# Late key stores behind the y loads, and scores eight tiles ahead, in a two-layer attention and expert kernel on one core

## The chip, the cores and the metric

The kernel runs on one core of one Trainium2 chip. The metric is the device time of one execution in microseconds, the median of several runs of the same kernel. The engines are named as in the profile: PE is TensorE, DVE is VectorE, ACT is ScalarE, POOL is GpSimd and SP is SyncE; PEld is TensorE's weight load, and a q behind a name is that engine's own instruction queue, from which DMAs are issued too.

## The reference, cut to what matters

4096 tokens (64 sequences of 64) of width 128 go through two layers. Each layer adds a gated attention against a context, and then a mixture of eight experts with two experts a token.

```python
x = x + jnp.tanh(g_xattn[0]) * _L0_xattn_ref(_layernorm(x), ctx_1024, ...)   # pooled queries and keys
x = x + jnp.tanh(g_ffn[0]) * _L0_ffn_ref(_layernorm(x), ...)                 # top 2 of 8 experts, relu
x = x + jnp.tanh(g_xattn[1]) * _L1_xattn_ref(_layernorm(x), ctx_1024, mask, ...)
x = x + jnp.tanh(g_ffn[1]) * _L1_ffn_ref(_layernorm(x), ...)                 # sorted pairs in 8 chunks, gelu

def _L1_xattn_ref(q_in, mem, mem_mask, Wq, Wk, Wv, Wo):                      # 16 heads of 8, 64 x 64 a sequence
    q = _split_heads(q_in @ Wq.T)
    k = _split_heads(mem @ Wk.T)
    v = _split_heads(mem @ Wv.T)
    scores = jnp.einsum('bhqd,bhkd->bhqk', q, k) / jnp.sqrt(jnp.float32(D_HEAD))
    scores = jnp.where(mem_mask, scores, -jnp.inf)
    attn = jax.nn.softmax(scores, axis=-1)
    out = jnp.einsum('bhqk,bhkd->bhqd', attn, v)
    ...
    return out @ Wo.T
```

## The kernel before

Each engine has its own instruction stream, written out by hand, and semaphores order the streams against each other. The tokens stand in X as 32 tiles of 128, in 8 chunks of 4 tiles and 4 pairs of chunks.

The time runs through seven stages. From 0 to about 216 us the first attention and the first layer's routing are computed; the keys of the second attention are computed here too, into k16, as two float16 parts (a high and a low one). From 216 to 396 us come the first experts: 40 tiles of 256 gathered rows, in rounds of 8 (XS_LEAD), each tile's rows loaded by SP and its results scattered into the DRAM tensor ys by POOL. From 396 to 480 us the results are added to X, normed, and turned into the queries of the second attention. The loop of the second attention takes from 480 to 660 us, the rest of the second routing to 742, the second experts to 850, and the last additions and stores the rest.

**Keys and queries through DRAM.** A chunk's key or query parts are stored to k_parts or q_parts in DRAM by parts_store (L598 to L601), three stores of 128 KB a chunk, with the head group r as the outermost dimension of the destination. SP stores keys 0 to 3 before the first experts, and keys 4 to 7 (keys_stored) at the end of its part of the first experts, behind the last row loads. Then it issues the eight loads of results (y_load, L665), 512 KB each; the last two reuse buffers and wait for the first combined chunks. Then come rows of ones into q3 and k3 (L672, L674) and the mask. For every chunk of queries it then stores the parts, and in between loads the first chunks' parts (load, L686 to L693, and load_blocks). k16 shares its memory with qmask, q3 and xnT1, so that whoever writes these has to wait for key stores. The semaphores qk_out[0] and qk_out[1] count the stores of even and odd chunks.

**From results to queries.** POOL adds the two rows of every token in place (L549, y_sum), and DVE adds the sum to X (combine, L1287). DVE norms a pair of chunks (L1292 to L1310, into XN). PE transposes (L994), ACT copies the transposed chunk to xnT1 (L1209), PE projects it and computes the router's logits, ACT writes the high part (L1212) and DVE the low part (L1590).

**The loop.** All engines run over g from G0 = -LEAD - 2 to NT + 10. In step g PE does scores_by_key(g) (keys against queries, the maxima subtracted inside the matmul), scores(g + LEAD) (queries against keys, only for the maxima), weigh(g - 2), heads_transposed(g - 3) and project_heads(g - 4). DVE reduces scores to maxima (L1716) and, once a chunk, makes nmax16 of them (L1722, L1725, L1287); PE transposes that (L1094), ACT copies it (L1244), and it goes to DRAM (max_rows, L442) and back into qmask (L445). For chunk 0 ACT issues store and read itself, the read behind its copies of the first transformed values (L1257); for the others SP does in load_max. PE transforms a chunk's values at g = 4k - 2. ACT takes exponentials (L1223, L1227), and POOL computes the low part of the probabilities (L555). Transposes of maxima, transformed values and the routing's ranks share bank 7 of the PSUM. load(c + 2) is issued by SP in the loop over chunks and waits for the scores by key of the chunk whose k3 buffer it takes.

**Second experts.** POOL gathers the first tiles' rows from xs (head_gathered, L570) and the rows where two experts share a tile (fixs, L577); HEAD0 says how many heads are gathered before the fixs. SP waits for the fixs before it stores them (L747) and goes on to its row loads.

Of the kernel before, what the change touches and what calls it, by code (L numbers as in the profile page):

```python
# [11 lines left out]
ALU = mybir.AluOpType  # L12
# [15 lines left out]
CT_TILES = 4  # L28
CHUNK = CT_TILES * P
NC = NTOK // CHUNK  # L30
# [22 lines left out]
MASKED = -60000.0  # L53
STORED = 32
HEAD = 6
HEAD0 = 5
YCOLS = 1024
XS_LEAD = 8

# [8 lines left out]
def build(nc, A, out):  # L68

    ctx = ExitStack()  # L70
    with ctx:
# [3 lines left out]
        def sem(name):  # L75
            return ctx.enter_context(nc.semaphore(name))
# [219 lines left out]
               ("stored", XS_LEAD), ("biased", 1))}  # L296
        rounds = [TILES[l] // XS_LEAD for l in range(2)]
        before = [0, rounds[0]]
        y_sum = sem("y_sum")
        x_ff = [sem(f"x_ff{l}") for l in range(2)]  # L300
        xn3, x3t_ps, x3t_sb = sem("xn3"), sem("x3t_ps"), sem("x3t_sb")
        qk_ps, qk_hi, qk_lo = sem("qk_ps"), sem("qk_hi"), sem("qk_lo")
        qk_out = [sem(f"qk_out{u}") for u in range(2)]
        mask_rows, mask_T, mask_sb, mask_out = (sem(f"mask_{k}") for k in ("rows", "T", "sb", "out"))
        blank, xnT1_read = sem("blank"), sem("xnT1_read")
        ones_in = sem("ones_in")
# [102 lines left out]
        DE, DEE = D + E, D + 2 * E  # L409
        PART_STORES = 3 * 16  # L410
        QK_LOADS = 3 + HG
        LEAD = 6
        LAST_LO = 5
        G0, G1 = -LEAD - 2, NT + 10
        BANK_RANK = (6, 7)
# [36 lines left out]
        def _(pool):  # L452
# [90 lines left out]
                    scatter(0, c, terms=(k,))  # L543
            experts(0)

            for c in range(NC):
                rows, s_, value = y_slot(0, c)
                pool.wait_ge(s_, value)
                g.tensor_tensor(rows[:, :, 0, :], rows[:, :, 0, :], rows[:, :, 1, :], ALU.add).then_inc(y_sum, 1)  # L549
            for step in range(NT + 16):  # L550
                if step < NT - LAST_LO:
                    pool.wait_ge(p_hi, step + 1)
# [44 lines left out]
        def _(sp):  # L597
# [30 lines left out]
            def keys_stored(c):  # L628
                sp.wait_ge(qk_lo, c + 1)
                parts_store(1, c, k16[:, c, :, :], qk_out[c % 2])  # L630
# [14 lines left out]
            def experts(l):  # L645
                def step(i, q):
                    wait(sp, ff["stored"][q], (i + before[l]) * STORED)
                    load_rows(sp, l, i * XS_LEAD + q, q)

                for q in range(0 if l == 0 else HEAD, XS_LEAD):  # L650
                    step(0, q)
                with sp.Fori(1, rounds[l]) as i:
                    for q in range(XS_LEAD):
                        step(i, q)
                if l == 0:
                    for c in range(NC // 2, NC):
                        keys_stored(c)
                for q in range(XS_LEAD):
                    sp.wait_ge(ff["stored"][q], STORED * (before[l] + rounds[l]))

# [6 lines left out]
            experts(0)  # L667
            for c in range(NC):
                y_load(0, c)
            for u in range(2):  # L670
                sp.wait_ge(qk_out[u], PART_STORES * (NC // 2))
            sp.dma_start(q3[96:97, :, :, :].rearrange("p u r n -> p (u r n)").rearrange("p (m n) -> p m n", n=P),  # L672
# [44 lines left out]
            for c in range(NC):  # L717

                sp.wait_ge(qk_lo, NC + c + 1)
                parts_store(0, c, q16[c], qk_out[c % 2])  # L720
                if c in (1, 2):
                    sp.wait_ge(qk_out[c - 1], PART_STORES * (NC // 2 + 1))
                    if c == 1:
                        sp.wait_ge(mask_out, 16)
                        sp.wait_ge(ones_in, 32)
                    load(c - 1)
                elif c in (3, 4):
                    load_blocks(c - 3)
            for c in range(NC):
                if c >= 2:  # L730
                    load_blocks(c)
                if c >= 1:
                    load_max(c)
                else:
                    for u in range(2):
                        sp.wait_ge(qk_out[u], PART_STORES * NC)
                if c + 2 < NC:
                    load(c + 2)
                w1_load(c)
# [17 lines left out]
        def _(pe):  # L757
# [314 lines left out]
            for g in range(G0, G1):  # L1072
                if 0 <= g < NT:
                    if g == 0:
                        pe.wait_ge(qk_lo, 2 * NC)
                    scores_by_key(g)
                if 0 <= g + LEAD < NT:
                    scores(g + LEAD)
                if g == -LEAD:
                    query(NP - 1)  # L1080
                if 0 <= g - 2 < NT:
                    weigh(g - 2)
                if 0 <= g - 3 < NT:
                    heads_transposed(g - 3)
                if 0 <= g - 4 < NT:
                    project_heads(g - 4)

                k = chunk_at(g, 3 - LEAD)
                if k is not None:
                    pe.wait_ge(n_ready, k + 1)  # L1090
                    before_rank = (g - 15) // 8 + 1
                    if before_rank >= 1:
                        pe.wait_ge(rt[1]["rank_read"], before_rank)
                    t.transpose(PS[:, 7, 0:P // 2].bitcast(F16), nmax16.rearrange("p k n -> p (k n)"), ident16[:])\  # L1094
                        .then_inc(nT_ps, 1)
                k = chunk_at(g, -2)
                if k is not None:
                    pe.wait_ge(nT_sb, k + 1)
                    for s in range(CT_TILES):
                        T = k * CT_TILES + s  # L1100
                        ins = mm(PS[:, 7, s * D:(s + 1) * D], ctT[:, T * P:(T + 1) * P], wv1T)
                    ins.then_inc(v9_ps, 1)
                for k in route_at("rank", g):
                    pe.wait_ge(v9_lo, min(2 * k + 5, NC))
                    route_rank(1, k)
            route_total(1)
            experts(1)
# [2 lines left out]
        def _(act):  # L1110
# [87 lines left out]
                             bc(zrow[:, 0:2 * D], 1, HG * HG * CHUNK // (2 * D)), ACT.Copy).then_inc(s_, 1)  # L1198

            for u in range(2):  # L1200
                act.wait_ge(qk_out[u], PART_STORES * (NC // 2))
            for u in range(2):
                blanked(qmask[:, u, :, :, :], q_blank)
            for p in range(NP):
                for c in (2 * p, 2 * p + 1):
                    act.wait_ge(x3t_ps, c + 1)
                    if c >= 2:
                        act.wait_ge(xnT1_read, c - 1)
                    a.activation(xnT1[:, c % 2, :], PS[:, BANK_X3[c % 2], :], ACT.Copy).then_inc(x3t_sb, 1)  # L1209
                for c in (2 * p, 2 * p + 1):  # L1210
                    act.wait_ge(qk_ps, NC + c + 1)
                    a.activation(q16[c][:, 0, :], PS[:, BANK_Q[c % 2], :], ACT.Copy, scale=QK_SCALE[0])\  # L1212
                        .then_inc(qk_hi, 1)
# [63 lines left out]
        def _(dve):  # L1277
# [363 lines left out]
            def combine(l, c):  # L1641
                rows, s_, value = y_slot(l, c)
                x = X[:, tiles(c), 0:D]
                if l == 0:
                    dve.wait_ge(y_sum, c + 1)
                else:
                    dve.wait_ge(s_, value)
                    link(tt(x, x, rows[:, :, 1, :], ALU.add))
                tt(x, x, rows[:, :, 0, :], ALU.add).then_inc(x_ff[l], 1)

            dve.wait_ge(x1_done, NC)
# [25 lines left out]
            for g in range(G0, G1):  # L1677
# [61 lines left out]
                    route_pack(1, c)  # L1739
                k = chunk_at(g, 3)  # L1740
                if k == 0:
                    for u in range(2):
                        dve.wait_ge(qk_out[u], PART_STORES * NC)
                if k is not None:
                    split_w1(1, w1raw1, k)
            route_table(1)
# [51 lines left out]
```

## Time and profile before

| | |
|---|---|
| median of 3 runs | 875.65 us (875.63 to 877.15) |
| the profiled execution | 883.09 us, its span 881.3 us |
| mean granted TensorE clock | 0.751 of full speed |
| busy share of the span | PE 61%, PEld 49%, DVE 53%, ACT 30%, POOL 45% |
| DMA | 76.42 MB, mean 87 GB/s |

The profiled execution is one run with the profiler on; its rows are microseconds from the start of the span. The difference of 7.44 us between its time and the median has to be kept in mind where a time worked out from its rows is held against the runs. In a timeline, consecutive instructions of one line and tile form one row, with their count; in brackets stands the engine's idle time before the row, and what ended it.

### The profile page before, as it was taken

How to read it: one execution, taken by the hardware profiler on the slowest of the kernel's cores; microseconds unless marked ns; L12 is line 12 of the kernel's file. 1: busy time of each engine (PE TensorE's matmuls, PEld its weight loads, DVE VectorE, ACT ScalarE, POOL GpSimd, SP SyncE). 2: the span in 40 equal slices, each digit the busy share in tenths (PEclk: the TensorE clock that was granted, in tenths of full speed). 3: DMA queues.
4: the chain of work that ended last, by engine and by line, in shares of the span. 5: the costliest groups of instructions: out<-in, count | busy, mean ns of one | idle time of the engine just before them, and what ended most of it. 6: DMA issues, size and time to landing. Idle time of an engine off the chain costs nothing.

```text
span 881.3 us, 15772 instructions
## 1 busy us (share of the span) xinstructions
PE 533.6 (61%) x4536; PEld 428.9 (49%) x4537; DVE 465.8 (53%) x1559; ACT 266.4 (30%) x443; POOL 398.8 (45%) x451
## 2 busy tenths in 40 slices
PE   2588865123788888960694665655632125999970
PEld 1256644000677777750562554544521024888860
DVE  4675777665132233226963679889674830222225
ACT  1220011221234334326222574553642111223210
POOL 5112036467154554546000452465736465555660
PEclk9787867555799999995555696566655556999995
DMA  8701001143222222236153442342204012222218
GB/s 210 216 25 36 13 26 43 34 107 108 58 71 65 67 63 62 74 91 203 33 194 108 122 115 78 92 117 56 47 25 142 31 47 78 68 71 72 73 43 286
DMA packets 72421, 76.42 MB, mean 87 GB/s; under 512 B 12216, under 2 KB 60600, under 8 KB 72296
## 3 DMA queue, kind: packets, MB, share of 16 engines
q1 hardware_dynamic: 57760, 50.97, 20.6%
q0 software_dynamic: 10224, 22.40, 8.5%
q10 hardware_dynamic: 4376, 2.26, 0.9%
q8 instruction: 34, 0.56, 0.3%
q14 instruction: 27, 0.22, 0.1%
HBM read 46.15 MB, written 29.34 MB: 86 GB/s over the span
## 4 chain that ended last, share of the span: by engine, by line
DVE 30%; PE 30%; issue 13%; another core or an unknown queue 11%; DMA 5%; ACT 4%; DVEq 2%; SPq 2%; POOL 2%; ACTq 0%; POOLq 0%
PE PS L761 27%; DVE work L1287 5%; DVE XN L1310 3%; DVE stats L1292 2%; DMA work<-ys 2%; DVE rtmp L1287 2%; DVE X L1287 2%; DVE work L1716 2%; DVEq L1613 2%; DVE mv L1295 1%; DVE rstd L1305 1%; DVE nwt L1303 1%; ACT work L1257 1%; DVE nwt L1287 1%
## 5 line engine op out<-in xcount | busy, mean ns | idle before, releaser
L761 PE MATMUL PS<-work 128*128 128x36 f16 (+6 forms) x1376 | 107.5, 257 | 93.0 <-DVE work L1287 68.6
L761 PE MATMUL PS<-w,work 128*128 x1152 | 147.6, 282 | 17.7 <-issue 12.0
L526 POOL DMA_INDIRECT ys<-work x144 | 141.2, 980 | 34.5 <-issue 34.5
L761 PEld LDWEIGHTS PS<-w,work 128*128 128x128 f32 x1152 | 135.9, 193 | 31.2 <-issue 30.1
L761 PEld LDWEIGHTS PS<-work 128*128 128x128 f16 (+3 forms) x1376 | 84.3, 135 | 115.3 <-issue 82.0
L1287 DVE TENSOR_TENSOR work<-PS,work 128x128 f32<-128x128 f32 (+4 forms) x130 | 51.0, 414 | 142.0 <-issue 79.1
L555 POOL TENSOR_TENSOR work<-XN,work 128x1024 f16<-128x1024 f32 x27 | 57.5, 2130 | 127.3 <-ACT work L1227 127.2
L761 PE MATMUL PS<-work,w1h 128*128 128x256 f16 x576 | 103.0, 279 | 15.1 <-issue 8.2
L515 POOL DMA_INDIRECT xs<-pack,adr_i x80 | 79.7, 997 | 66.9 <-DVE adr_i L1473 31.9
L1181 ACT ACTIVATE work<-PS,b 128x256 f32<-128x256 f32 x160 | 62.7, 476 | 120.1 <-PE PS L761 73.6
L761 PE MATMUL PS<-work,w1l 128*128 128x256 f16 x288 | 80.2, 278 | 4.7 <-issue 4.6
L524 POOL TENSOR_TENSOR turn<-lane 1x1 f32<-1x1 f32 x72 | 16.8, 233 | 112.1 <-DVE work L1619 109.7
L1619 DVE TENSOR_SCALAR work<-PS,work 128x128 f32<-128x128 f32 x64 | 19.5, 346 | 89.7 <-PE PS L761 69.4
L761 PEld LDWEIGHTS PS<-work,w1h 128*128 x576 | 52.9, 99 | 27.6 <-issue 21.7
L515 POOL DMA_INDIRECT xs<-work,adr_i x48 | 47.4, 988 | 32.6 <-issue 13.7
L1184 ACT ACTIVATE work<-PS 128x1024 f32<-128x1024 f32 x32 | 32.2, 1023 | 93.7 <-remote 52.0
L761 PE MATMUL PS<-work,W 128*128 128x512 f32 x60 | 50.7, 971 | 8.1 <-DVE work L1287 3.4
L1227 ACT ACTIVATE work<-XN 128x1024 f16<-128x1024 f32 x32 | 33.8, 1057 | 62.8 <-PE PS L761 51.5
L1716 DVE TENSOR_REDUCE work<-PS 128x16 f32<-128x1024 f32 x32 | 39.1, 1220 | 24.1 <-PE PS L761 24.1
L932 PE MATMUL PS<-ident,work 128*128 128x128 f16 x288 | 29.0, 226 | 36.3 <-DMA work<-xs,headadr_i 19.5
L1601 DVE COPY work<-PS 128x512 f16<-128x512 f16 x72 | 30.1, 419 | 36.6 <-PE PS L932 27.4
L932 PEld LDWEIGHTS PS<-ident,work 128*128 128x128 f16 x288 | 22.8, 102 | 39.5 <-issue 34.5
(253 smaller groups left out, 842.5 us busy)
## 6 DMA issues: line engine op xcount, KB each, us to landing
work<-xs SPq DMA_DIRECT2D x132, 65.0 KB
work<-ys SPq DMA_DIRECT2D x12, 512.0 KB, 6.1
k_parts<-work SPq DMA_DIRECT2D x24, 128.0 KB
w<-k_parts SPq DMA_DIRECT2D x8, 384.0 KB
work<-q_parts SPq DMA_DIRECT2D x8, 384.0 KB
work<-k_parts SPq DMA_DIRECT2D x32, 96.0 KB
work<-q_parts SPq DMA_DIRECT2D x32, 96.0 KB
ys<-work POOLq DMA_INDIRECT x144
```

The source lines that it names most:

```text
L515: g.indirect_dma_start(xs[l], bass.IndirectOffsetOnAxis(adr_i[:, k, T:T + 1], 0), pack_of(l, c)[:, s, k, :].bitcast(U32), None)\
L526: g.indirect_dma_start(ys[l], bass.IndirectOffsetOnAxis(xin[:, q, u, :].bitcast(U32)[:, D:D + 1], 0), yrow[:, q, u, :], None).then_inc(ff[ ...
L555: g.tensor_tensor(p16[:, step % 2, 1, :], pexp[:, step % 2, :], p16[:, step % 2, 0, :], ALU.subtract).then_inc(p_lo, 1)
L761: return t.matmul(o, lhsT, rhs, start=start, stop=stop, skip_group_check=True)
L932: ins = t.transpose(o[:, h, u, :], xin[:, q, u, h * D:(h + 1) * D], ident16[:])
L1181: ins = a.activation(hid[:, v, c, :], PF[:, b * 512 + c * TILE:b * 512 + (c + 1) * TILE], ACT.Relu, bias=b1[:, ds(e * FC + c, 1)], scale=1 ...
L1184: ins = a.activation(hid[:, v, :, :].rearrange("p c n -> p (c n)"), banks(b, 1024), ACT.Gelu, scale=1 / WSCALE)
L1227: a.activation(p16[:, T % 2, 0, :], pexp[:, T % 2, :], ACT.Copy).then_inc(p_hi, 1)
L1287: return v_.tensor_tensor(o, x, y, op)
L1310: ins = v_.tensor_scalar(XN[:, slot + s, :], X[:, T, 0:D], mv[:, T, 0:1], rstd[:, T:T + 1], ALU.subtract, ALU.mult)
L1601: v_.tensor_copy(xgT[:, v, :, :].rearrange("p h n -> p (h n)"), PS[:, v, 0:TILE].bitcast(F16))\
L1716: v_.tensor_reduce(rmaxq[:, c % 2, s, :], banks(0, 1024).rearrange("p (h k) -> p h k", h=H), AX, ALU.max).then_inc(s_max, 1)
```

## The change

Keys 4 to 7 are stored after the y loads instead of at the end of the first experts. ACT blanks qmask as soon as the first four chunks' keys are stored, and waits for all key stores ahead of its copies into xnT1 for chunks 0 and 1. POOL's additions of the two result rows are removed, and DVE adds both rows itself. LEAD becomes 8, so that scores run eight tiles ahead of scores_by_key and a chunk's maxima are transposed at g = 4k - 5. The stores of query chunk 2 get a semaphore of their own (q2_out); load(2) waits for that chunk alone, and all other query stores are waited for ahead of load(3). PE's guards for bank 7 are adapted. HEAD0 becomes 4.

```diff
-HEAD0 = 5
+HEAD0 = 4
...
-            for c in range(NC):
-                rows, s_, value = y_slot(0, c)
-                pool.wait_ge(s_, value)
-                g.tensor_tensor(rows[:, :, 0, :], rows[:, :, 0, :], rows[:, :, 1, :], ALU.add).then_inc(y_sum, 1)
...
-                if l == 0:
-                    for c in range(NC // 2, NC):
-                        keys_stored(c)
...
             for c in range(NC):
                 y_load(0, c)
+            for u in range(2):
+                sp.wait_ge(qk_out[u], PART_STORES * (NC // 4))
+            for c in range(NC // 2, NC):
+                keys_stored(c)
             for u in range(2):
                 sp.wait_ge(qk_out[u], PART_STORES * (NC // 2))
...
-                parts_store(0, c, q16[c], qk_out[c % 2])
+                parts_store(0, c, q16[c], q2_out if c == 2 else qk_out[c % 2])
...
                 else:
+                    sp.wait_ge(q2_out, PART_STORES)
+                if c == 1:
                     for u in range(2):
-                        sp.wait_ge(qk_out[u], PART_STORES * NC)
+                        sp.wait_ge(qk_out[u], PART_STORES * (NC - 1 + u))
                 if c + 2 < NC:
                     load(c + 2)
...
-        LEAD = 6
+        LEAD = 8
...
-                    before_rank = (g - 15) // 8 + 1
+                    before_rank = (g - 16) // 8 + 1
...
                     pe.wait_ge(nT_sb, k + 1)
+                    ranks_before = len([at_ for at_ in ROUTE["rank"] if at_ < g])
+                    if ranks_before >= 1:
+                        pe.wait_ge(rt[1]["rank_read"], ranks_before)
...
                     pe.wait_ge(v9_lo, min(2 * k + 5, NC))
+                    pe.wait_ge(nT_sb, min((g + 5) // CT_TILES + 1, NC))
                     route_rank(1, k)
...
             for u in range(2):
-                act.wait_ge(qk_out[u], PART_STORES * (NC // 2))
+                act.wait_ge(qk_out[u], PART_STORES * (NC // 4))
...
                     if c >= 2:
                         act.wait_ge(xnT1_read, c - 1)
+                    else:
+                        for u in range(2):
+                            act.wait_ge(qk_out[u], PART_STORES * (NC // 2))
                     a.activation(xnT1[:, c % 2, :], PS[:, BANK_X3[c % 2], :], ACT.Copy).then_inc(x3t_sb, 1)
...
-                if l == 0:
-                    dve.wait_ge(y_sum, c + 1)
-                else:
-                    dve.wait_ge(s_, value)
-                    link(tt(x, x, rows[:, :, 1, :], ALU.add))
+                dve.wait_ge(s_, value)
+                link(tt(x, x, rows[:, :, 1, :], ALU.add))
                 tt(x, x, rows[:, :, 0, :], ALU.add).then_inc(x_ff[l], 1)
...
                 if k == 0:
+                    dve.wait_ge(q2_out, PART_STORES)
                     for u in range(2):
-                        dve.wait_ge(qk_out[u], PART_STORES * NC)
+                        dve.wait_ge(qk_out[u], PART_STORES * (NC - 1 + u))
```

## Rows read from the trace of the kernel before

**Rows 1.** Timeline of PE: start, us, instruction, count [idle before, releaser].

```profile
422.66 2.05 PE L994 MATMUL PS<-ident,XN 128*128 128x128 f32 x8 [21.29 <-DVE XN L1310]
...
463.64 1.08 PE L761 MATMUL PS<-work 97*64 97x256 f16 x8 [1.33 <-DVE work L1716]
...
488.36 0.29 PE L1094 MATMUL PS<-ident,work 128*128 128x128 f16 x1 [3.86 <-DVE work L1287]
```

**Rows 2.** Chain of waits, 430 to 482 us: start, us, what.

```profile
468.65 5.08 DMA max_rows<-work
...
473.80 6.24 DMA work<-max_rows
```

**Rows 3.** Timeline of ACT: expert tiles, first query copy, first values.

```profile
354.69 1.57 ACT L1181 ACTIVATE work<-PS,b 128x256 f32<-128x256 f32 x4 [2.60 <-PE PS L761]
...
370.80 1.57 ACT L1181 ACTIVATE work<-PS,b 128x256 f32<-128x256 f32 x4 [2.36 <-PE PS L761]
...
390.50 1.57 ACT L1181 ACTIVATE work<-PS,b 128x256 f32<-128x256 f32 x4 [3.15 <-issue]
...
423.79 0.60 ACT L1209 ACTIVATE work<-PS 128x512 f32<-128x512 f32 x1 [5.77 <-PE PS L994]
...
470.14 1.39 ACT L1257 ACTIVATE work<-PS 64x512 f16<-64x512 f32 x2 [2.68 <-PE PS L761]
```

**Rows 4.** Timeline of SP's DMA issues: start, us in which they were issued.

```profile
370.06 15.04 SPq L601 DMA_DIRECT2D k_parts<-work  x12
...
410.25 3.25 SPq L665 DMA_DIRECT2D work<-ys  x2
...
462.73 8.63 SPq L601 DMA_DIRECT2D q_parts<-w1l  x6
```

**Rows 5.** Register loads of L1179, 340 to 371 and 371.5 to 391.5 us, ns min/median/max.

```profile
L1179 ACTq TENSOR_LOAD <-eidx_i x8: 273/278/286, 341.7 to 370.2; - x8
...
L1179 ACTq TENSOR_LOAD <-eidx_i x4: 950/1132/1220, 374.6 to 389.2; - x4
```

**Rows 6.** Windows: busy us of PE, PEld, DVE, ACT, POOL; clock, DMA share, GB/s.

```profile
406.00:418.00 12.00, 0.00 (x0) 0.00 (x0) 7.05 (x24) 12.00 (x2) 8.43 (x7) 0.50 1.07 344
...
466.00:471.00 5.00, 4.20 (x25) 3.05 (x25) 1.87 (x5) 1.12 (x3) 0.00 (x0) 0.50 0.27 96
```

**Rows 7.** Waits of SP, 480 to 660 us: total us, times, longest.

```profile
SPq L445 <- DMA max_rows<-work: 1.3, 1, 1.3
```

**Rows 8.** Timeline of DVE, 408 to 452 us.

```profile
424.78 1.64 DVE L1292 BATCH_NORM_STATS2 stats<-X 128x6 f32<-128x128 f32 x8
...
429.64 2.14 DVE L1310 TENSOR_SCALAR XN<-X,mv,rstd 128x128 f32<-128x128 f32 x8
...
442.32 1.29 DVE L1287 TENSOR_TENSOR X<-X,work 128x512 f32<-128x512 f32 x2
```

**Rows 9.** Timeline of POOL, 396 to 425 us.

```profile
409.72 1.62 POOL L549 TENSOR_TENSOR work<-work 128x512 f32<-128x512 f32 x1 [0.23 <-DMA work<-ys]
```

**Rows 10.** Timeline of SP, the first and the last issue of load(3).

```profile
493.80 0.31 SPq L689 DMA_DIRECT2D w<-k_parts  x1
...
497.71 0.54 SPq L693 DMA_DIRECT2D work<-mask_row  x1
```

**Rows 11.** Timeline of PE: scores by key 3, 4, 7 and 8.

```profile
493.05 0.64 PE L761 MATMUL PS<-work,w 104*64 104x256 f16 x8
...
498.42 1.08 PE L761 MATMUL PS<-work,w 104*64 104x256 f16 x8
...
508.99 0.64 PE L761 MATMUL PS<-work,w 104*64 104x256 f16 x8
...
515.23 1.08 PE L761 MATMUL PS<-work,w 104*64 104x256 f16 x8
```

**Rows 12.** DMA issues, 430 to 500 us: count, KB each, median us to landing.

```profile
w<-in_w SPq DMA_DIRECT2D x2, 256.0 KB, 2.8
```

**Rows 13.** Timeline of POOL, 710 to 745 us.

```profile
726.63 0.95 POOL L577 DMA_INDIRECT work<-xs,fixadr_i  x1 [0.30 <-issue]
```

More of the change, by code:

```diff
@@ L298, in build @@
         before = [0, rounds[0]]
-        y_sum = sem("y_sum")
         x_ff = [sem(f"x_ff{l}") for l in range(2)]
@@ L303, in build @@
         qk_out = [sem(f"qk_out{u}") for u in range(2)]
+        q2_out = sem("q2_out")
         mask_rows, mask_T, mask_sb, mask_out = (sem(f"mask_{k}") for k in ("rows", "T", "sb", "out"))
```

## The prediction

> **What bounds the kernel now.** I read the waits of TensorE first, from the end of the first experts to the start of the second attention. No engine is full there. What sets the end is a chain of hand-overs: TensorE stands idle 21.29 us until VectorE has normed the first two chunks, and 3.86 us ahead of the second transpose of maxima [rows 1]. Between the two, the chain of waits leads through DRAM: chunk 0's maxima go there in 5.08 us and come back in 6.24 us, and only then, at 480.0, can the first scores by key start [rows 2]. ScalarE's timeline shows two more things. The last tiles of the first experts slow down: 354.69 to 370.80 is 16.1 us for four tiles, 370.80 to 390.50 is 19.7 us. And the first copy of a transposed query chunk starts at 423.79, the step that all later query work follows [rows 3]. SyncE's queue explains the first: its twelve stores of late keys are issued from 370.06 for 15.04 us, within the slow tiles; the same queue is as slow with stores of query parts, six in 8.63 us [rows 4]. So the stretch 370 to 500 is a chain in which nearly each microsecond counts, and the change moves most of its members.
>
> **The change, part by part.** The profiled execution took 883.09 us, the median of the three runs is 875.65; I sum against 883.09 and take off the difference of 7.44 at the end.
>
> *Keys out of the experts.* The twelve stores leave the slow tiles. If these fall back to the pace before, 19.7 - 16.1 = 3.6 us come off. For it speaks that the register loads on ScalarE's queue rise from 0.278 to 1.132 us in just these tiles [rows 5], with the stores and nothing else new on SyncE. Bounds: 0, if something else slows the last round, to -3.6. I take **-3.6**.
>
> *Keys behind the y loads.* The stores now stand behind the eight loads of y, and ScalarE's copies of transposed chunks 0 and 1 wait for all of them. Two windows price this. While the y loads run, from 406 to 418, the DMA engines are full (share 1.07, 344 GB/s); while only part stores run, the share is 0.27 and 96 GB/s are moved, although SyncE has more to issue [rows 4, 6]. So a part store keeps about four of sixteen engines busy, and queueing more of them does not help. The y loads fill these four too, until 418: 12 us at 344 GB/s are 4.13 MB, and eight loads of 512 KB are 4.19. Twelve stores of 128 KB are 1.57 MB, at 96 GB/s 16.4 us; the last one's landing takes 1.3 us by SyncE's wait for a store of maxima [rows 7]. That ends at 418 + 16.4 + 1.3 = 435.7, against 423.79 for the copy that waits: **+11.9**. On the same four engines the order doesn't matter, as their work adds up. Bounds: drained at the y loads' 344 GB/s, 1.57 MB take 4.6 us, the stores end at 423.9 and cost nothing; started beside the y loads, when SyncE has issued the last of them, at about 411.7 (before, the last two took from 410.25 for 3.25 us [rows 4], and they come a little earlier without GpSimd's additions), they end at 429.4, +5.6.
> The Trainium skill, "DMA: Bandwidth & Descriptors", section "Why a DMA increments its semaphore by 16 and not by 1", has a transfer run on the largest number of engines up to 16 that divides the slowest dimension of both sides; here that is 4 rows against 128 partitions, so 4. By that rule and the window's 344 GB/s, a store stream would get a quarter, 86 GB/s, and the stores would take 18.2 us, 1.8 more than I use. It speaks against moving such stores to where somebody waits.
>
> *Additions to VectorE.* GpSimd's eight additions go; VectorE does two of 0.65 us a chunk instead of one (1.29 for two [rows 8]), so 1.3 to 1.4 more a pair. In the first pair it gains at first: chunk 1's y has landed when GpSimd's second addition starts, 409.72 [rows 9]; two additions of VectorE would end at 411.1, and a norm without GpSimd at work beside it takes 7.0 us (424.78 to 429.64 + 2.14 in pair 1), so pair 0 would be normed at 418.1 [rows 8], 5.7 sooner than the copy at 423.79. That is not worth anything here: the copies wait for the keys until 435.7. Pairs 0 and 1 are normed in that wait, pair 2's additions are paid back by query parts that no longer wait for pair 1's norm, and only pair 3's stay: **+1.4**. Without that wait, the 5.7 us would count, and the additions of three pairs against it.
>
> *Eight scores ahead.* Ahead of the first scores by key there are now two more scores. One step is 1.33 idle for VectorE's maximum and 1.08 of matmul, 2.4 us [rows 1]. The first chunk of values is transformed two scores later than before, 4.8 us, and ScalarE issues the read of the maxima only after it has copied these values. Before, that copy was over at 470.14 + 1.39 = 471.5 [rows 3], 2.3 us ahead of the read's issue at 473.80, which waited for the store; so the read comes 2.5 us later at most. Store and read take 5.08 and 6.24 us while query stores still drain on their engines [rows 2, 4], and a later read finds fewer of them in front of it. Bounds 0 (all given back) and +2.5; I take **+1.0**.
> In return the second transpose of maxima is done ahead of the loop, and its 3.86 us wait goes [rows 1]. GpSimd's low parts of the first two tiles still have to be done before the first weighing, so I take **-2.4** between -1.0 and -3.9.
>
> *Loads against their use.* The load of chunk c+2 is still issued after the last scores by key of chunk c, but its first scores come two tiles sooner, right behind the next scores by key. SyncE issues load(3) from 493.80 to 497.71 + 0.54, 4.45 us [rows 10]. From the end of scores by key 3 (493.69) to the end of number 4 (499.50) there are 5.8 us, for 7 and 8 6.7 us, mean 6.25 [rows 11]. With a landing of 2.8 us, as for 256 KB of weights in this stretch [rows 12], a load is ready 7.25 us after its release, 1.0 late, for five chunks 5 us; one of them should fall into a step in which TensorE waits for VectorE anyway: **+4**. Bounds: landing 1.3 us [rows 7], 0; landing 5.08 as for the maxima [rows 2], 3.3 late, some +13 with one absorbed.
>
> *The rest at nothing.* The wait of load(3) on its own stores, and of load(2) on chunk 2's alone, comes earlier than that on all, but the data drain through the same four engines until about 480 anyway [rows 2, 4]; what it could give is in the -2.4. The guards for bank 7 and the rank wait for transposes that stand just ahead in the same step: 0 to +2.6, hidden by TensorE's waits for VectorE. HEAD0 changes the order of 19 gathers 1.25 us apart (0.95 and 0.30 idle [rows 13]): the fix store that SyncE waits for comes two gathers, 2.5 us, sooner, but the first tiles use what heads hold; 0 to -2.5, taken as 0.
>
> Sum: -3.6 + 11.9 + 1.4 + 1.0 - 2.4 + 4.0 = +12.3, so 895.4 profiled and **888.0 us** as a median.
>
> **The rivals.**
> *The key stores are early enough (other side).* One mechanism: part stores drain beside the y loads, on engines that these leave, and end by 418. Then VectorE alone sets the pace: -3.6 - 5.7 (pair 0 normed at 418.1) + 4.2 (additions of the three pairs after it) + 1.0 - 2.4 + 4.0 = -2.5, **873.1**. It decides from stores done below 419; at 423.9 the gain of 5.7 is lost, only pair 3's additions stay (+1.4), and the time is 876.0. For it: nothing but the free engines in the part stores' window. Against it: 16.4 us of draining from any start after 405.
> *A smaller wait.* Stores that start at 411.7 beside the y loads give 12.3 - 6.3 = +6.0, **881.7**; loads that land in time, with the whole 3.86 us gained at the start and no dearer maxima, give 12.3 - 4 - 1.5 - 1.0 = +5.8, **881.5**. For it: TensorE waits for VectorE at most steps, which can take up a late load.
> *The slow tiles stay.* The last round is slow for another reason than the stores; 3.6 us are not gained: **891.6**. Against it stands how closely the register loads follow the stores [rows 4, 5].
> *Loads late.* Landing at 5 us each time: +9 more, **897**.
>
> **How the numbers follow.** The forecast, within 884.5 to 890.5, gets 0.50; the smaller wait 0.22; slow tiles 0.13; keys early 0.10; loads late 0.05. About 1.75 us (0.2%) is what a measurement can tell from no change. Keys early is half faster and half same; a little of the smaller wait could reach same or faster if both of its kinds come together. Faster 0.10, same 0.07, slower 0.83. Leaving out keys early below and the loads above gives 878 to 893.5.
>
> **What would show it.** Right: the first ScalarE copy of a transposed chunk near 432 (435.7 - 3.6), waiting for a store of keys; the last eight tiles at 4.0 us and register loads at 0.3 us; a first scores by key near 489, still behind the maxima; no wait for maxima in the second loop step; TensorE waiting for loads of parts at every fourth tile. Wrong: a copy at or before 424, or tiles still at 4.9 us. The prediction falls with the drain rate of the key stores above all: each microsecond there is one in the end.

## The result, and the profile after

The changed kernel takes 891.3 us in the median of 10 runs (888.08 to 896.22), the kernel before 878.76 us in 10 runs beside them (875.63 to 888.71). The ratio is 1.0134, 95% interval 1.0094 to 1.0173: slower by 1.3%, where +12.3 us on 875.65, a ratio of 1.0141, was forecast. The profiled execution has a span of 889.3 us, 8.0 above the one shown of before.

The wait for late keys came as worked out. SP's queue in the changed kernel (start, us in which the DMAs were issued):

```profile
411.53 16.43 SPq L597 DMA_DIRECT2D k_parts<-work  x12
...
471.29 8.64 SPq L597 DMA_DIRECT2D q_parts<-w1l  x6
480.04 1.41 SPq L686 DMA_DIRECT2D w<-k_parts  x1
```

The windows of the changed kernel, over the y loads and over the key stores behind them (the last three columns are clock, DMA share and GB/s):

```profile
406.00:418.00 12.00, 0.82 (x4) 0.72 (x4) 9.23 (x42) 12.00 (x2) 0.00 (x0) 0.50 1.06 342
419.00:433.00 14.00, 0.23 (x2) 0.00 (x0) 8.20 (x40) 0.00 (x0) 0.00 (x0) 0.50 0.27 96
```

The stores are issued from 411.5, beside the y loads, but the engines are as full until 418 as before [rows 6]. Then 96 GB/s at a share of 0.27 remain, exactly the pace of part stores before. ACT's timeline shows who pays:

```profile
370.34 1.57 ACT L1184 ACTIVATE work<-PS,b 128x256 f32<-128x256 f32 x4 [1.98 <-issue]
...
390.49 1.57 ACT L1184 ACTIVATE work<-PS,b 128x256 f32<-128x256 f32 x4 [2.72 <-PE PS L760]
...
435.33 1.08 ACT L1215 ACTIVATE work<-PS 128x512 f32<-128x512 f32 x2 [17.33 <-DMA k_parts<-work]
...
483.77 0.36 ACTq L445 DMA_DIRECT2D work<-max_rows  x1
```

ACT sits 17.33 us for the last key store and copies at 435.33, where before it copied at 423.79 [rows 3]. In the last tiles of the experts five tiles now take 20.15 us (370.34 to 390.49), 4.03 each, and the register loads there have fallen from 1.132 us [rows 5] to 0.275:

```profile
L1182 ACTq TENSOR_LOAD <-eidx_i x5: 274/275/286, 374.1 to 389.9; - x5
```

DVE was ready long before, and it carries the additions:

```profile
415.92 2.13 DVE L1316 TENSOR_SCALAR XN<-X,mv,rstd 128x128 f32<-128x128 f32 x8
...
453.62 2.73 DVE L1293 TENSOR_TENSOR X<-X,work 128x512 f32<-128x512 f32 x4
```

Pair 0 is normed at 418.05 (418.1 was worked out), and a pair's additions take 2.73 us instead of 1.29 [rows 8]. PE's timeline at the start of the loop:

```profile
488.66 0.29 PE L1093 MATMUL PS<-ident,work 128*128 128x128 f16 x1 [3.98 <-DVE work L1293]
492.18 1.08 PE L760 MATMUL PS<-work,w 104*64 104x256 f16 x8 [3.23 <-DMA work<-max_rows]
494.46 1.08 PE L760 MATMUL PS<-work 97*64 97x256 f16 x8 [1.21 <-DMA work<-mask_row]
```

The second transpose of maxima now comes ahead of the first scores by key; its wait of 3.98 us (3.86 before [rows 1]) is still there. It merely lies under the read of chunk 0's maxima, issued at 483.77 and used by PE at 492.18: 8.4 us from issue to use, against 6.4 before (473.80 to 480.18, of which 6.24 are the read itself [rows 2]). Then scores 8 wait for the load of chunk 2, which SP could issue only at 480.04, when its last query stores were out.

**Stage by stage.** For all kernels I read the same starts off the timelines. M is POOL's turn (L524) of the eighth tile from the end of the first experts; "copy 1" and "copy 7" are ACT's copies of transposed chunks 0 and 6, "maxima" ACT's copy of the first maxima (L1244 before), "exp" the first and the last exponential, "heads" the first head gather. Each number is the us from the column before it, in one execution; late_keys' was a slow one, 892.09 us against a median of 880.34, and its M comes 13.2 us later than that of before, ahead of everything in this table.

| kernel | M to copy 1 | copy 7 | maxima | first exp | last exp | heads | end |
|---|---|---|---|---|---|---|---|
| before | 56.0 | 27.4 | 16.0 | 14.1 | 176.3 | 56.4 | 167.3 |
| after | 65.0 | 28.3 | 12.3 | 17.4 | 180.3 | 50.4 | 165.3 |
| late_keys | 64.9 | 24.8 | 12.0 | 14.3 | 176.6 | 50.4 | 166.4 |
| lead_8 | 55.0 | 27.4 | 12.1 | 15.5 | 182.4 | 56.1 | 165.8 |
| late_and_lead_8 | 65.1 | 24.9 | 12.0 | 16.0 | 181.8 | 56.1 | 164.2 |
| sums_on_DVE | 51.5 | 31.3 | 16.0 | 12.1 | 174.9 | 56.2 | 164.5 |
| early_keys | 50.9 | 31.4 | 12.5 | 17.3 | 181.2 | 50.4 | 165.3 |
| split_moved | 65.0 | 28.2 | 16.0 | 15.5 | 179.2 | 50.2 | 164.7 |
| read_first | 64.8 | 28.2 | 12.5 | 15.0 | 182.4 | 56.0 | 163.4 |
| before_wide | 53.9 | 26.6 | 13.9 | 10.5 | 177.5 | 50.4 | 165.7 |
| changed_wide | 53.0 | 28.2 | 13.5 | 14.1 | 176.1 | 50.4 | 164.5 |
| early_wide | 47.7 | 31.4 | 12.5 | 14.1 | 177.2 | 56.1 | 166.4 |
| sums_wide | 48.4 | 31.3 | 12.6 | 10.1 | 176.2 | 56.2 | 163.4 |
| changed_wide_split | 52.7 | 28.3 | 16.0 | 14.1 | 178.2 | 50.3 | 164.3 |

After less before: 9.0 + 0.9 - 3.7 + 3.3 + 4.0 - 6.0 - 2.0, and 2.5 ahead of M, where nothing is changed (370.3 against 367.8): +8.0. Two of these terms can't be put down to the change. "Maxima" is 16.0 in four kernels and 12.0 to 12.6 in eight, "heads" 56 in seven and 50 in seven, also among kernels whose code in that stretch is the same. For maxima the granted clock goes with it, 0.50 (the lower of its two levels, 1.2 GHz, throughout) in split_moved and 0.76 (a mean over 1.2 and 2.4 GHz) in the changed kernel, which do the same work there. In the 28 us ahead PE was about as busy in both, 24.65 us in split_moved and 23.12 in the changed kernel. The windows, of split_moved and then of the changed kernel:

```profile
461.00:477.00 16.00, 11.24 (x53) 7.39 (x53) 7.82 (x12) 2.38 (x5) 0.00 (x0) 0.50 0.37 127
...
463.00:476.00 13.00, 8.24 (x56) 5.37 (x56) 8.65 (x14) 2.46 (x5) 0.00 (x0) 0.76 0.40 139
```

For heads it is a wait of POOL for DVE ahead of the scatters, 11.28 us in sums_on_DVE and 5.02 in before_wide, both with the tail of the kernel before.

So the two executions shown put the change too low by up to 9.7 us; without these two terms and the 2.5 ahead of M, 15.2 us are left of the trace. That is an upper figure, as the columns are not independent: split_moved has 16.0 and then 15.5 where the changed kernel has 12.3 and then 17.4, with the same work. The runs, which average over such accidents, say 8.3 to 15.2 (0.94% to 1.73% of 878.76).

### The profile page after: what moved, and what is told of

It reads as the page before. It is cut to its first block, busy times and chain, and to the rows that moved or that the text cites. A ratio compares the mean times of both kernels' runs of the same rounds, so it can differ in the third digit from the quotient of the medians.

```text
span 889.3 us, 15778 instructions
## 1 busy us (share of the span) xinstructions
PE 532.8 (60%) x4536; PEld 430.3 (48%) x4537; DVE 466.8 (52%) x1567; ACT 266.1 (30%) x443; POOL 387.4 (44%) x443
## 4 chain that ended last, share of the span: by engine, by line
DVE 25%; PE 24%; issue 18%; another core or an unknown queue 8%; POOL 6%; SPq 6%; DMA 6%; ACT 5%; ACTq 1%; DVEq 1%; POOLq 0%
PE PS L760 22%; POOL ys L526 5%; DVE work L1293 4%; SPq L597 3%; DVE XN L1316 2%; DMA work<-ys 2%; DVE stats L1298 2%; DVE X L1293 2%; DVE rtmp L1293 1%; DMA work<-mask_row 1%; DMA k_parts<-work 1%; DVE work L1719 1%; ACT work L1184 1%; SPq L634 1%
## 5 line engine op out<-in xcount | busy, mean ns | idle before, releaser
L524 POOL TENSOR_TENSOR turn<-lane 1x1 f32<-1x1 f32 x72 | 16.8, 233 | 110.7 <-DVE work L1625 108.7
```

## The experiments

Theory 1 was the prediction: the key stores' drain on a few DMA engines, plus the lead's maxima and late loads. The rivals: that the lead of eight costs the most; that the stores are slow for another reason; and for the loop, that DVE's step is crowded rather than the loads late. Ratios are against the kernel before on the same chip.

**early_keys.** The changed kernel, keys 4 to 7 early again.

```diff
-            for c in range(NC // 2, NC):
-                keys_stored(c)
...
+                if l == 0:
+                    for c in range(NC // 2, NC):
+                        keys_stored(c)
...
-                act.wait_ge(qk_out[u], PART_STORES * (NC // 4))
+                act.wait_ge(qk_out[u], PART_STORES * (NC // 2))
```

> The changed kernel with keys 4 to 7 stored at the end of the first experts again, and ACT waiting for all of them before it blanks qmask; the rest of the change stays. Theory 1 (the prediction: the key stores behind the y loads cost about 11.5 us, the lead of eight another 4 to 6): ACT's first copy of a transposed query chunk near 418 instead of 435, the slow expert tiles are back, and the time is 0 to 4 us above the kernel before, some 9 us below the changed one. Theory 2 (the lead of eight is what costs): the time stays 8 to 12 us above the kernel before.

Measured: 879.94 us, ratio 1.0013 (0.9981 to 1.0046). Undoing the late keys takes back all but a little of the loss. From M to copy 1 it is 50.9 us instead of 65.0. Theory 1 holds, theory 2 falls.

**late_keys.** The kernel before with the late keys alone.

```diff
-                if l == 0:
-                    for c in range(NC // 2, NC):
-                        keys_stored(c)
...
+            for c in range(NC // 2, NC):
+                keys_stored(c)
...
+                    else:
+                        for u in range(2):
+                            act.wait_ge(qk_out[u], PART_STORES * (NC // 2))
```

> The kernel before with the late key stores alone: keys 4 to 7 behind the y loads, ACT's waits as in the changed kernel; lead 6, POOL's additions and HEAD0 as before. Theory 1: the first copy of a transposed chunk near 435 or, with the tail of the experts 3.6 us faster, near 432; 8 to 11 us above the kernel before. Theory 2: at most 3 us above it.

Measured: 880.34 us, ratio 1.0041 (0.9995 to 1.0087), some 3.6 us. Theory 1's 8 to 11 us were missed: the interval ends at 7.6 us, and it holds the at most 3 of theory 2. The copy is as late as theory 1 has it:

```profile
445.76 1.08 ACT L1213 ACTIVATE work<-PS 128x512 f32<-128x512 f32 x2 [17.07 <-DMA k_parts<-work]
```

That is 64.9 us behind M, 8.9 more than before. But copy 7 follows 24.8 us later instead of 27.4: during the wait DVE has normed pairs 0 and 1, whose sums POOL had added, and what is left for it behind the wait is shorter. So late keys alone are worth 6.3 us at copy 7; the 3.6 of the runs are less still.

**before_wide and changed_wide.** Stores of parts with 128 as the outermost dimension on both sides, in the kernel before and in the changed one.

```diff
-                    sp.dma_start(rows.rearrange("i r n -> r i n"), parts16[:, part, :]).then_inc(s_, 16)
+                    sp.dma_start(rows.rearrange("i r n -> (i r) n"), parts16[:, part, :]).then_inc(s_, 16)
...
-        return w.reshape(D, HG, HG, DH).transpose(0, 1, 3, 2).reshape(D, D)
+        return w.reshape(D, HG, HG, DH).transpose(0, 3, 2, 1).reshape(D, D)
```

> The changed kernel with the stores of key and query parts written so that both sides have 128 as the outermost dimension: the columns of the key and query weights are permuted in the input array, so that the partitions of a part stand in the order of its rows in DRAM. Same bytes, same rows in DRAM, same result. Theory 1 (a store of parts keeps four engines busy, and that sets the end of the wait): the twelve key stores drain in about 5 us, the first copy comes near 424, the maxima's store and read take under 3 us each, and the time is 12 to 16 us below the changed kernel. Rival: the stores are slow by their packets of 1 KB or by their issue, whatever the order; then nothing changes.

> The kernel before with the same wide stores. Theory 1: the last tiles of the first experts keep some of their slowness only if it comes from bytes, store and read of the first maxima fall from 5.1 and 6.2 us to under 3 each, and the time is 4 to 9 us below the kernel before. Rival (stores slow by packets or issue): no change.

Measured: changed_wide 873.65 us, ratio 0.9893 (0.9815 to 0.9970), against 1.0134 of the changed kernel; before_wide 875.69 us, ratio 0.9971 (0.9925 to 1.0017). The same bytes to the same rows of DRAM now take SP 6.85 us to issue instead of 16.43, and the engines stay full until they are through. By their bytes the y loads are done by 421, so that the window from 421 to 424 shows the stores alone; SP, a window and ACT of changed_wide:

```profile
414.04 6.85 SPq L597 DMA_DIRECT2D k_parts<-work  x12
```

```profile
421.00:424.00 3.00, 0.73 (x4) 0.32 (x2) 2.90 (x8) 0.00 (x0) 0.00 (x0) 0.50 1.09 378
```

```profile
425.77 1.09 ACT L1215 ACTIVATE work<-PS 128x512 f32<-128x512 f32 x2 [5.28 <-DMA k_parts<-work]
```

The wait for keys shrinks from 17.33 to 5.28 us, and M to copy 1 from 65.0 to 53.0. That settles the largest term of the sum: the stores were slow by the order of their outermost dimension, not by their packets, which are of about 1 KB in both (without those under 512 B, 1114 for 1.14 MB from 420 to 432 in the changed kernel, 1099 for 1.13 MB from 421 to 424 here). The issue became quicker with the order, so that it was no limit of its own. The Trainium skill, "DMA: Bandwidth & Descriptors", section "Why a DMA increments its semaphore by 16 and not by 1", has a DMA run on the largest number of engines up to 16 that divides the slowest dimensions of both sides, which makes 16 for 128 and 128 and 4 for 128 and 4. The traces agree, with 378 GB/s at a share of 1.09 against 96 at 0.27.

The times fit less well. changed_wide lies 2.4%, some 21 us, below the changed kernel by the two ratios, more than the 12 to 16 expected, with a wide interval. In before_wide store and read of the first maxima take 3.45 and 4.06 us, not under 3 each, and 2.5 us are gained, with an interval from -1.5 to 6.6 that tells the 4 to 9 of theory 1 from no change only in part.

In before_wide the keys stay early, issued within 5.76 us. One register load of ACT falls into that time and takes 517 ns, the others 274 to 279, and the tiles keep a pace of 4.0 us (377.37 to 397.29 for five). So the slow tiles came from the narrow stores, whose drain is long and in which a load takes 950 to 1220 ns [rows 5]; wide stores slow a load too, but by less and for a short time:

```profile
L1179 ACTq TENSOR_LOAD <-eidx_i x6: 274/277/517, 376.7 to 396.7; - x6
```

**split_moved.** The changed kernel, the split of expert weights two steps later.

```diff
-                k = chunk_at(g, 3)
+                k = chunk_at(g, 5)
                 if k == 0:
```

> The changed kernel with DVE's split of the next expert weights two loop steps later (chunk_at(g, 5) for chunk_at(g, 3)), so that it no longer stands in the step that now also makes the chunk's maxima. Theory 1 (the crowd: values' low part, maxima and split in one step of DVE are what the loop lost): from the first exponentials to the last 3 to 4 us less than the 180.3 of the changed kernel, and 2 to 4 us below it in time. Theory 2 (as predicted: loads of parts come too late for the scores eight ahead): no change in the loop.

Measured: 885.01 us, ratio 1.0097 (1.0058 to 1.0136), within the interval of the changed kernel; the loop 179.2 us. From exponential 4 to 5 it takes 4.61 us, against 5.48 in the changed kernel and 3.59 before. With the split out of the way, PE waits for the load there:

```profile
508.35 1.91 PE L760 MATMUL PS<-work 97*64 97x256 f16 x32 [0.74 <-DMA work<-mask_row]
```

Neither theory alone: of the 1.9 us lost at this chunk's start about 0.9 come back, and under them lies a load that is 0.7 late. But the split costs where it now stands, 5.0 us instead of 4.1 from exponential 6 to 7, and from 4 to 16 the time is 65.5 us against 65.8 of the changed kernel. The 3 to 4 us expected of theory 1 did not come, and DVE's crowded step is not the bulk of what the loop lost.

**read_first.** The changed kernel, chunk 0's maxima read by SP ahead of the load of chunk 2.

```diff
-                    if k == 0:
-                        act.wait_ge(q_blank, 1)
-                        act.wait_ge(n_out, 32)
-                        max_loaded(act, 0)
...
                 else:
+                    sp.wait_ge(q_blank, 1)
+                    sp.wait_ge(n_out, 32)
+                    max_loaded(sp, 0)
                     sp.wait_ge(q2_out, PART_STORES)
```

> The changed kernel with the read of chunk 0's maxima issued by SP, ahead of the load of chunk 2, instead of by ACT behind its copies of the first values. Theory 1 (the read takes 8.4 us because the load of chunk 2, issued 3.7 us ahead of it, goes through the same DMA engines): the read is issued near 481.5, takes 3 to 6 us, and the first scores by key start 3 to 7 us sooner than 492.2; half of it may be lost again where scores 8 wait for their load. Theory 2 (it is the query stores still in the queues): the first scores by key at 490 or later, as the stores drain to about 489; no change in time.

Measured: 888.53 us, ratio 1.0152 (1.0086 to 1.0217): nothing gained. From the copy of the first maxima to the first exponential it is 15.0 us instead of 17.4, and then scores 8 wait 3.02 for the load that now comes second:

```profile
483.38 1.07 PE L763 MATMUL PS<-work,w 104*64 104x256 f16 x8 [0.84 <-DMA work<-max_rows]
487.48 1.07 PE L763 MATMUL PS<-work 97*64 97x256 f16 x8 [3.02 <-DMA work<-mask_row]
```

From its issue at 476.03 the read takes 7.3 us until the scores start, not the 3 to 6 of theory 1, though the load of chunk 2 is no longer ahead of it; with wide stores it takes 4.06 to 4.34. That speaks for the query stores that still drain, as theory 2 has it; which of the two transfers goes first only moves the wait.

**sums_on_DVE.** The kernel before without POOL's additions.

```diff
-            for c in range(NC):
-                rows, s_, value = y_slot(0, c)
-                pool.wait_ge(s_, value)
-                g.tensor_tensor(rows[:, :, 0, :], rows[:, :, 0, :], rows[:, :, 1, :], ALU.add).then_inc(y_sum, 1)
...
+                dve.wait_ge(s_, value)
+                link(tt(x, x, rows[:, :, 1, :], ALU.add))
```

> The kernel before with POOL's additions gone and DVE adding both rows; nothing else of the change. The prediction said the first pair would be normed 5.7 us sooner and the other three pairs 1.4 us later each: ACT's first copy 5 to 9 us sooner after the end of the first experts than the 27.1 us of the kernel before, the seventh copy 1 to 5 sooner, and the time 1 to 5 us below the kernel before. Rival: POOL does its additions in parallel for nothing, and the four pairs' extra 5.6 us of DVE cost as much as the first pair gains; within 1 us.

Measured: 874.93 us, ratio 0.9988 (0.9951 to 1.0025). Copy 1 comes 4.5 us sooner behind M, and 3.9 of that are gone at copy 7 (31.3 instead of 27.4). That leaves 0.6 us, less than the 1 to 5 expected: the trace is with the rival. The runs, with -1.1 us and an interval from -4.3 to 2.2, don't tell the two apart.

**early_wide.** The changed kernel with both early keys and wide stores, each as above.

> The changed kernel with early keys and wide stores together. If the stores' four engines and the wait for keys are all that holds the rest of the change back: the last expert tiles at 26.5 us for eight instead of 28.9, the first copy about 18 us after the end of the first experts, and 10 to 16 us below the changed kernel, 4 to 8 below the kernel before. If the lead of eight costs in itself (5 us in the loop): no better than the changed kernel with wide stores alone.

Measured: 876.98 us, ratio 1.0003 (0.9961 to 1.0044). Its trace has the shortest way to copy 1 (47.7 us), and its time is no better than that of changed_wide, whose interval is wide; so has it the second expectation. What the lead costs shows against sums_wide below, which lacks only the lead with its guards and q2_out, and HEAD0: early_wide is 0.9% or 7.9 us slower, with intervals that don't touch, and in the traces 4.0 us of that lie ahead of the first exponential and 1.0 in the loop.

**lead_8.** The kernel before with LEAD 8, its guards and q2_out.

```diff
-        LEAD = 6
+        LEAD = 8
```

> The kernel before with the lead of eight, its guards and the semaphore of query chunk 2 alone: keys early, POOL's additions, HEAD0 5. Theory 1 (two more scores ahead cost at the read of the first maxima and at the loads, and give back one wait): from the copy of the first maxima to the first exponential 16 to 17.5 us instead of 14.1, the loop 180 to 182 us instead of 176.3, and 3 to 8 us above the kernel before. Rival (as the prediction's term: +1.0 - 2.4 + 4.0): 2 to 3 us above it.

Measured: 882.49 us, ratio 1.0041 (1.0011 to 1.0071), 3.6 us, within the 3 to 8 of theory 1 and just above the rival's 2 to 3; the interval of 1.0 to 6.2 us doesn't tell them apart. The trace shows what had been left out of the sum: scores 8 wait 5.03 us for the load of chunk 2, whose issue begins when the last query stores are out, at 472.70.

```profile
484.89 1.07 PE L764 MATMUL PS<-work 97*64 97x256 f16 x8 [5.03 <-DMA work<-mask_row]
```

**late_and_lead_8.** The changed kernel with POOL's additions and HEAD0 5 again.

```diff
-HEAD0 = 4
+HEAD0 = 5
...
+                g.tensor_tensor(rows[:, :, 0, :], rows[:, :, 0, :], rows[:, :, 1, :], ALU.add).then_inc(y_sum, 1)
...
+                if l == 0:
+                    dve.wait_ge(y_sum, c + 1)
```

> The changed kernel with POOL's additions and HEAD0 5 again: late keys and the lead of eight without the rest. If the parts add up, it is the sum of both alone, 6 to 11 us above the kernel before, and 1 to 4 below the changed kernel, as DVE's extra additions are not paid back behind late keys. Rival (late keys and lead hinder each other): as far above the kernel before as the changed kernel, 10 to 12 us.

Measured: 888.88 us, ratio 1.0105 (1.0075 to 1.0136), some 9 us. Late keys (0.41%) and lead (0.41%) add up to 0.82%, inside that interval, but so is most of the rival's 10 to 12 us; the runs don't decide. To copy 7 the trace has 65.1 + 24.9 = 90.0 us, the changed kernel 93.3: 3.3 us for DVE's additions, which before the late keys cost nothing (82.8 in sums_on_DVE against 83.4).

**sums_wide.** The kernel before with DVE's additions and wide stores, as above.

> The kernel before with DVE's additions and the wide stores: early keys, lead of six. From the traces so far: expert tail 26.5 us for eight tiles, the first copy 18 to 21 us after it, the first maxima's way through DRAM 10.5 to 12; 4 to 9 us below the kernel before. Rival: the gains of the two don't add up, as the seventh copy waits for DVE's additions; 2 us below it.

Measured: 871.42 us (870.01 to 874.51), ratio 0.9913 (0.9884 to 0.9942), 7.6 us below the kernel before, as expected, with an interval from 5.1 to 10.2 that leaves out the rival's 2, and the best of all measured here with a tight interval. The way of the first maxima, from its chain of waits:

```profile
465.48 2.74 DMA max_rows<-work
468.29 4.34 DMA work<-max_rows
```

7.1 us instead of 11.3 [rows 2], and from the copy of the first maxima to the first exponential 10.1, somewhat less than the 10.5 to 12 expected.

**changed_wide_split.** The changed kernel with wide stores and the later split.

> The changed kernel with wide stores and the split of weights two steps later. If late keys cost nothing once they drain in 5 us, and the lead of eight once DVE's step is emptier: 4 to 9 us below the kernel before, loop 174 to 176 us. If the loads come late anyway: loop 177 or more, 0 to 4 below.

Measured: 874.42 us, ratio 0.9972 (0.9938 to 1.0007), loop 178.2 us. The loop is as long as the second expectation had it, although PE waits for loads in it only 1.0 us, in two places.

## Why the prediction was right, and where it was not

*The time.* Slower by a ratio of 1.0141 was forecast, 1.0134 measured, and 891.3 lies in the range 878 to 893.5. In us it is 3.3 above the 888.0 and just outside 884.5 to 890.5, as the kernel before ran 3.1 us longer in these runs, too. The sum came out by the right mechanism for its largest term and by some luck between the others.

*Keys out of the experts and behind the y loads* (-3.6 + 11.9 = +8.3): from M to copy 1 +9.0 us in the trace, with 96 GB/s as used. Shown by early_keys, which takes it back, and by changed_wide, which makes the stores quick and leaves 5.28 us of the wait. The first copy came at 435.33, not near 432, with M 2.5 us later than before. The rival that the stores find free engines beside the y loads is refuted by the windows. The slow tiles came from the narrow stores, as the register loads show, with them and without.

*Additions to VectorE* (+1.4): +0.9 from copy 1 to copy 7. That the first pair's gain is hidden was right as well: sums_on_DVE gains 4.5 us at copy 1, the changed kernel nothing. But between this term and the one before it luck had a hand. At copy 7 the late keys alone cost 6.3 us, not 8.3, and DVE's additions behind them 3.3, not 1.4; only together do they come near the 9.7 that was forecast.

*That each microsecond of the drain is one in the end* was too strong. It holds with DVE's additions behind the wait (copy 7 is 9.9 us later behind M). With POOL's additions, late_keys is 8.9 later at copy 1 and only 6.3 at copy 7.

*Eight scores ahead* (+1.0 - 2.4): this step failed by size, and one wait was read wrongly. From the first maxima to the first exponential the changed kernel takes 3.3 us more, above the bound of 2.5: the load of chunk 2 now goes ahead of the read, and both find query stores that still drain. With narrow stores, and the read left to ACT, it is 15.5 to 17.4 us with the lead of eight and 12.1 to 14.3 without, 2.8 in the mean, so that one pair of traces says little to a microsecond. And the 3.86 us of the second transpose were moved ahead of the first exponential, where they lie under that read. Where wide stores make the read quick they come out: in changed_wide PE waits 3.98 us for the second maxima right ahead of the first scores by key, and the lead costs 3.6 to 4.0 us to the first exponential (14.1 against 10.1 and 10.5) and gives 2.8 back in exponentials 0 to 4 (15.5 against 18.3). In the changed kernel exponentials 0 to 4 take 16.9 us instead of 18.3, a gain of 1.4; in lead_8 even 2.5 more than before (20.8), as scores 8 stand 5.03 us. The sum counted five loads, of chunks 3 to 7, and held the one of chunk 2 to be covered by the -2.4; that load was the worst.

*Loads against their use* (+4): the size was near by luck, and this step failed. From exponential 4 to 16 the changed kernel takes 65.8 us, before 60.3, so +5.5; it is 64.3 to 66.2 in all kernels with the lead of eight and narrow stores, 63.0 to 64.6 with wide ones, and 60.0 to 60.6 in the five without that lead. But PE does not wait for loads of parts at every fourth tile: in the whole loop of the changed kernel it waits for them in two places, 1.8 us in all, and 1.2 of these are chunk 2's, which was not in this term. Nor is DVE's step, which now holds both the maxima and the split, the bulk of it (split_moved). Of the 5.5 us, 1.9 fall between exponentials 4 and 8, and 3.5 between 8 and 12, where TensorE's granted clock differs most; the windows around the latter, of the kernel before and of the changed one:

```profile
517.00:533.00 16.00, 11.41 (x199) 9.44 (x197) 12.48 (x28) 12.52 (x20) 8.67 (x5) 0.92 0.49 127
...
529.00:548.00 19.00, 13.95 (x189) 11.30 (x191) 13.73 (x30) 11.98 (x20) 8.30 (x5) 0.68 0.35 104
```

These are means over 1.2 and 2.4 GHz. In the stretch ahead, exponentials 4 to 8, PE was busy 12.46 of 16.74 us before and 12.62 of 18.62 in the changed kernel. Near a clock of 0.8 there is no loss: from exponential 8 to 12 changed_wide, with the lead of eight, takes 16.3 us, and late_keys, without it, 16.3 too. Whether the lead brought the clock down or it fell by chance is not shown.

*The rest at nothing.* HEAD0, which was not tested alone: heads to end is 163.4 to 167.3 us with 5 and 163.4 to 166.4 with 4, no difference. The rank guards left no mark in the waits of PE.

What stays open: why the stretches "maxima" and "heads" have two lengths from one execution to another (their clock and POOL's wait are seen, not their cause), and how the lead's price in the loop divides between DVE's crowd, late loads and the granted clock, since split_moved moved the time by less than the intervals.

## What to carry to other kernels

Before a store is moved to where somebody waits for it, read the bandwidth of such stores from a window in which they run alone; a share far below one with a queue that still has work, as 0.27 here, hints that they use few engines, and here the order of their dimensions was worth more than their place. A wait that goes away in one step may only have moved under a longer one, so price the chain to the first dependent result and not the wait. And where a run ahead is lengthened, count the first load of the loop too, the one that has all earlier stores in front of it.

## What was not expected of the hardware

Register loads of ScalarE's queue take 0.275 us, and about 1.1 while narrow stores are issued beside them (0.95 to 1.22, [rows 5]); with wide stores of the same bytes at the same place the median stays at 0.277, as only one load of six falls among them, and that one takes 0.517. The same stretch of projections and scores takes 12.3 us at a mean granted clock of 0.76 and 16.0 at 0.50, the level of 1.2 GHz, with the same work, without anything in the code to tell the two apart.
